# Self-attention: mask and scores of the next pair ahead of the products with the values

**Profiler page.** How to read it: one execution, slowest core, us unless ns; L and a number is a source line. 1 busy time by engine, 2 the same in 40 slices (tenths; PEclk the granted TensorE clock), 3 DMA queues, 4 the chain that set the end, 5 groups by cost and what they waited for, 6 DMA issues and landing times.

```text
span 352.6 us, 8709 instructions
## 1 busy us (share of the span) xinstructions
PE 314.4 (89%) x2990; PEld 264.8 (75%) x3001; DVE 264.4 (75%) x736; ACT 223.4 (63%) x447; POOL 173.0 (49%) x214
## 2 busy tenths in 40 slices
PE   8899899999999978889898967569998999999991
PEld 4588788888878856667677745128998999999991
DVE  3598877878768886789899875977688788766730
ACT  2467668576587667474544664402598988999770
POOL 2667856427254163334433324641456866685423
PEclk9999999999999999999999998999999999999997
DMA  6925425144162003920000011003628866966122
GB/s 206 366 59 148 64 92 149 7 146 96 53 156 37 22 0 127 337 76 17 31 30 15 31 46 45 1 2 85 216 39 275 233 194 211 302 167 176 17 30 30
DMA packets 28175, 38.22 MB, mean 108 GB/s; under 512 B 5168, under 2 KB 21680, under 8 KB 28144
## 3 DMA queue, kind: packets, MB, share of 16 engines
q1 hardware_dynamic: 25168, 33.88, 31.3%
q0 software_dynamic: 2976, 3.93, 6.1%
HBM read 33.60 MB, written 4.21 MB: 107 GB/s over the span
## 4 chain that ended last, share of the span: by engine, by line
PE 47%; DVE 16%; issue 13%; ACT 11%; DMA 5%; POOL 5%; POOLq 1%; SPq 0%; ACTq 0%; DVEq 0%
ACT hid_h L1542 4%; ACT bank L1543 4%; PE bank L845 3%; PE bank L482 3%; PE bank L493 3%; DMA shared<-rstd_dram 3%; PE bank L846 3%; PE bank L847 3%; PE bank L505 3%; DVE over L1160 3%; PE bank L459 2%; PE bank L830 2%; PE bank L832 2%; PE bank L831 2%; PE bank L418 2%
## 5 line engine op out<-in xcount | busy, mean ns | idle before, releaser
L1751 POOL DMA_INDIRECT out<-y,tok_out x16 | 29.8, 1863 | 34.0 <-ACT y L1513 31.8
L845 PE MATMUL bank<-w_h,hid_h 128*128 128x256 f32 x128 | 37.4, 292 | 2.2 <-DVE hid_l L1237 2.2
L1237 DVE TENSOR_TENSOR hid_l<-bank,hid_h 128x512 fp32r<-128x512 f32 x32 | 22.1, 692 | 21.8 <-ACT bank L1543 21.7
L1542 ACT ACTIVATE hid_h<-bank,b 128x256 fp32r<-128x256 f32 x64 | 33.0, 515 | 6.0 <-PE bank L832 5.7
L1319 ACT ACTIVATE arena<-arena,nmx 128x256 f32<-128x256 f32 x64 | 29.1, 502 | 11.8 <-DVE nmx L954 11.7
L830 PE MATMUL bank<-exT_h,w_h 128*128 128x256 f32 x128 | 36.3, 283 | 0.0
L846 PE MATMUL bank<-w_l,hid_h 128*128 128x256 f32 x128 | 35.7, 279 | 0.0
L847 PE MATMUL bank<-w_h,hid_l 128*128 128x256 f32 x128 | 35.6, 279 | 0.0
L831 PE MATMUL bank<-exT_l,w_h 128*128 128x256 f32 x128 | 35.6, 278 | 0.0
L832 PE MATMUL bank<-exT_h,w_l 128*128 128x256 f32 x128 | 35.6, 278 | 0.0
L1543 ACT ACTIVATE bank<-bank,b 128x256 f32<-128x256 f32 x64 | 31.6, 494 | 0.0
(11 more groups left out here) (252 smaller groups left out, 969.7 us busy)
## 6 DMA issues: line engine op xcount, KB each, us to landing
shared<-in_w SPq DMA_DIRECT2D x16, 1024.0 KB, 9.0
shared<-in_ctxT SPq DMA_DIRECT2D x8, 512.0 KB, 7.1
shared<-in_ctx SPq DMA_DIRECT2D x8, 512.0 KB, 6.2
shared<-rstd_dram SPq DMA_DIRECT2D x7, 256.0 KB, 5.3
b<-in_b SPq DMA_DIRECT2D x8, 128.0 KB, 3.8
out<-x SPq DMA_DIRECT2D x8, 128.0 KB, 1.7
h_dram<-hh SPq DMA_DIRECT2D x8, 128.0 KB, 1.7
arena<-in_x SPq DMA_DIRECT2D x1, 640.0 KB, 8.8
```

Source lines behind the costliest of these rows:

```text
L845: mm(to, hid_h[:, f, cols], w2_h[u][:, f, :], start=(f == 0), stop=False)
L1237: v.tensor_tensor(hid_l[:, fs, :], bank[k][:, :].rearrange("p (f n) -> p f n", f=2), hid_h[:, fs, :].bitcast(FP32), ALU.subtract).then_inc ...
L1542: a.activation(hid_h[:, f, :], features, ACT.Gelu, bias=bias)
L1751: g.indirect_dma_start(out[:, :], bass.IndirectOffsetOnAxis(ap=tok_out[u][q][:, :], axis=0), y[u][q][:, :], None, compute_op=ALU.add).then ...
```

**Old kernel.**

- median of 3 runs: 355.53 us
- the profiled execution: 354.45 us, span 352.6 us
- granted TensorE clock, mean: 0.989
- busy in the span: PE 314.4 us (89%), DVE 264.4 us (75%), ACT 223.4 us (63%), POOL 173.0 us (49%)
- from 185.8 to 195.3 us (one pair): PE 8.54 us, DVE 8.67 us, ACT 4.37 us, POOL 3.86 us of 9.50 us

**Task.**

```python
qkv = (x @ W_qkv + b_qkv).reshape(b, s, h, 3 * hd)      # b=16, s=64, h=16, hd=16
q, k, v = qkv[..., :hd], qkv[..., hd:2 * hd], qkv[..., 2 * hd:]
logits = jnp.einsum('bshd,bkhd->bhsk', q, k) / np.sqrt(hd)
logits = jnp.where(mask[None, None, :, :], -jnp.inf, logits)   # mask: k_pos > q_pos
attn = jax.nn.softmax(logits, axis=-1)
out = jnp.einsum('bhsk,bkhd->bshd', attn, v).reshape(b, s, d)
return out @ W_out + b_out
```

**Modification.** TensorE alone is reordered. `attn_scores(n + 1)` is issued in step n, between `ao_project(n - 1)` and `attn_values(n)`; before, the same work was the first of step n+1. Pair 0's scores are issued at the start of step 0. All other engines keep their order, and no buffer is added.

```diff
             def attn_end(n, u):
 
-                attn_scores(n)
                 ao_transpose(n - 1)
                 prob_transpose_attn(n, 0)
                 ao_project(n - 1)
...
                 if not proj:
                     attn_end(n, u)
                     return
-                attn_scores(n)
+                if not post:
+                    attn_scores(0)
                 if second:
                     h_transpose(n - 2, u)
...
                 prob_transpose_attn(n, 1)
                 if post:
                     ao_project(n - 1)
+
+                attn_scores(n + 1)
                 pe.wait_ge(av_set, n + 1)
                 at_least(pe, ao_step, 2 * n)
```

**Outcome.** The edit cost 1.9% of the run time.

| | before | after |
|---|---|---|
| median | 355.32 us (354.77 to 355.6, 4 runs) | 362.24 us (360.42 to 363.62, 4 runs) |
| ratio | | 1.019, 95% interval 1.0159 to 1.0222 |
| the profiled execution | 354.45 us, span 352.6 us | 363.41 us, span 361.7 us |
| mean granted TensorE clock | 0.989 | 0.970 |

The four runs after the change took 363.41, 363.62, 361.06 and 360.42 us at mean granted clocks of 0.970, 0.975, 0.985 and 0.984: the two with the lower clock are the two longer ones.

A forecast was written before the change was run, and what follows sets the result against it. It took the bound to be the chain from products through VectorE's attn_norm and hh to TensorE's L651. Five boundaries (3.75 us), the first (1.1 us) and the last (0.7 us) summed to 5.5 us: 361.0 us, range 358.5 to 362.8.

The forecast's parts named there:

- Scores that are ready sooner gain nothing: On VectorE in the attention stage: earlier scores save no time, as their row maxima stand behind attn_norm.
- hh loses its stretch beside GpSimd's hid_l: On VectorE before TensorE's L651: hh would no longer overlap hid_l and take 0.41 us, not 0.81 us.
- 0.75 us later at each of five middle boundaries: TensorE's L651 between pairs: late products delay attn_norm and hh (done near 186.55 against 185.80), 3.75 us over five boundaries.
- the first boundary: First of seven boundaries between pairs: TensorE must wait for the block keys, shifting everything after by about 1.1 us.
- the last (0.7 us): Last of seven boundaries between pairs: the maxima wait for attn_norm 0.7 us more.
- 0.4 us returned at five boundaries if attn_norm stays in the wait for f_rstd: Rival at five boundaries: early products, hh escaping hid_l, 0.4 us back each, ending at 353.5 us; chance of faster 0.05.

**Why the prediction was right in direction and range, and where its sum was wrong.**

**The cause.** The kernel got slower because mask and scores, put ahead of the products of probabilities and values, push the products back by 1.46 us, and VectorE, which works its list in order, has `attn_norm` (which needs the products) ahead of hh (the normalised rows, whose transpose is TensorE's first work in the next step). The reciprocal of attn_norm waited 7.5 us in all for the products, which it had not done before, and TensorE's waits for hh rose from 3.4 to 6.3 us. With the mask alone ahead and the scores behind the products the kernel took 354.62 us, as before the change (ratio 0.9981, 0.9946 to 1.0016); so it is the 1.1 us of scores, added to the 0.43 us of mask, that exceeds the slack. That the place of attn_norm carries the cost is shown by four kernels, with either order on TensorE and either order on VectorE: over the five middle boundaries between pairs, at full clock, the new TensorE order took 2.17 us more (47.85 to 50.02 us) with attn_norm ahead of hh, and 0.52 us less (50.18 to 49.66 us) with hh ahead of attn_norm. The longer waits had a second effect, of about the same size: TensorE's granted clock fell twice in the stage.

**"Scores that are ready sooner gain nothing": right.** The row maxima, which read the scores, stand behind attn_norm on VectorE. Nothing was saved: the distance from the start of the output projection to the transpose of hh grew from 4.23 to 4.69 us.

**"hh loses its stretch beside GpSimd's hid_l": right.** Before, hh ran beside hid_l, a subtraction on GpSimd, and was stretched by it; after, it took 0.40 us and not 0.81 us, which hides part of the delay. The Trainium skill, "SBUF — State Buffer", section "SBUF: two separate sides", calls the port pair that VectorE and GpSimd share an exclusive lock: of a GpSimd operation and a VectorE operation in a two-port mode or with two SBUF inputs, the one that starts first has the pair for its whole instruction, and the other is fully blocked. No run here shows whether hh is such an operation. The trace shows the stretch, but less than a full block: before the change hh started 0.06 us behind a hid_l of 0.72 us and ended 0.15 us behind its end. A full block would have put its end about 0.4 us behind, an estimate from the 0.41 us that hh takes alone.

**"0.75 us later at each of five middle boundaries": mis-sized.** It was 0.46 us at the one that was read, and 2.17 us over the five (0.43 us each) where 3.75 us had been put. The products started 1.46 us later, not 1.56, and attn_norm began 1.17 us behind their start, where the forecast had about 1.3 us: 1.13 us of products and 0.2 us for the hand-over to VectorE. The hand-over measured 0.04 us. The terms for the first boundary (1.1 us, where the scores must wait for the block keys) and the last (0.7 us) came out at 1.06 and 0.52 us. In the table the stretches run from one projection of q and k to the next; "at full clock" is the changed kernel with idle matmuls in TensorE's wait for hh:

| stretch | before | changed, at full clock | changed | foreseen |
|---|---|---|---|---|
| first boundary | 10.65 us | 11.71 us (+1.06) | 11.72 us | +1.1 |
| five middle ones | 47.85 us | 50.02 us (+2.17) | 52.92 us | +3.75 |
| last projection to last products | 11.81 us | 12.33 us (+0.52) | 12.32 us | +0.7 |
| stage | 70.31 us | 74.06 us (+3.75) | 76.96 us (+6.65) | +5.5 |

The timed runs of the kernel with idle matmuls give a ratio of 1.0072 (1.0044 to 1.0099), that is 1.6 to 3.5 us with 2.5 us in the middle; so the order alone costs some 2.5 to 3.75 us and not 5.5 us.

**The term that was missing: the clock.** The prediction named none. In the profiled execution the granted clock fell to 0.58 and 0.57 over two stretches of 4 us, right behind stretches of 3 us with TensorE busy for 1.51 and 1.40 us; those two pairs took 11.7 us each and not the 10.1 and 10.4 us that they take at full clock, 2.9 us together. Four idle matmuls per step, put into the wait, kept the clock full in the stage and brought the kernel from 362.24 to 357.66 us, although hh still ended every wait. All ten of its runs were shorter than all four of the changed kernel. So a clock cost is shown. What is not shown is a rule for when the clock falls: in the same execution a wait of 1.70 us, with TensorE busy for 1.30 of 3 us, was not followed by a drop. The Trainium skill, "TensorE: Matmul & The Clock Gate", section "What's actually happening", says that the array's clock is passed at half rate by default and that activity is what releases it; the experiment agrees, since useless activity was enough. The direction and the path were foreseen, but the closeness of the total, 362.24 us against 361.0 us, is luck: an order cost that was put too high stands beside a clock cost that was not counted.

**"0.4 us returned at five boundaries if attn_norm stays in the wait for f_rstd": did not happen.** f_rstd is the factor from GpSimd that hh needs. That way to a faster kernel asked for products early enough for attn_norm to end before f_rstd came; they were 1.46 us later. It was also put too high: before the change hh took 0.81 us at only three of the five boundaries, 0.56 us at one and 0.41 us at one, so some 1.35 us and not 2.0 us could have come back.

**Moving hh ahead of attn_norm is no repair.** In the changed kernel this gave 359.58 us, less than 362.24 us but more than the 355.13 us of the kernel before. The wait for the products was gone from hh, but attn_norm then stood in VectorE's working time ahead of the maxima, and the five middle pairs took 50.50 us against 50.41 us with idle matmuls and the old order on VectorE. What it gained over the changed kernel is the clock, which stayed full over these boundaries. The same order in the kernel before took 357.84 us (three of four runs at 355.97 to 358.94 us, one at 361.46 us).

**What stays open.** The profiled execution after the change also reached the stage 2.5 us later, at 140.67 us, with a granted clock of 0.58 from 12 to 15 us. The change did not cause that: the changed kernel with idle matmuls and the one with hh ahead of attn_norm, whose work up to there is the same, were there at 138.55 and 138.27 us, with the clock full from 12 to 15 us, against 138.16 us before. The kernel before was not run with idle matmuls, so the split between order and clock is less sure in the timed runs than in the traces: the medians give 2.5 us to the order and 4.6 us to the clock, the traces 3.75 and 2.9 us in the stage. And it stays open why some waits were followed by a drop of the clock and others of the same length or longer were not.

**What to carry to other kernels.**

Before work is moved ahead of something on an in-order engine, ask who waits for what is pushed back, and measure that consumer's slack in the trace: here it was about half a microsecond (the reciprocal of attn_norm started 0.54 us behind the end of the products), so the mask of 0.43 us was free, and mask and scores together, 1.46 us, were not. Work that becomes ready sooner is worth nothing while its consumer's place in its own list comes behind the thing delayed. And when a reorder lengthens TensorE's idle stretches, a clock term belongs in the sum; a few idle matmuls in the wait are a cheap test of it, and here took 4.6 of the 6.9 us away.

**What the runs showed of the hardware that I had not expected.**

The clock came down behind waits of little over a microsecond. Of the five waits for hh in the profiled execution after the change, those of 1.29 and 1.60 us were followed by a drop and the three of 1.14 us were not. But the length of the wait does not decide it: the wait of 1.70 us at the first boundary of the same execution was not followed by a drop, nor was one of 1.49 us for hh in the old kernel with hh ahead of attn_norm. Counted from products to products, pairs took 11.71 and 11.67 us with a drop and 9.97 to 9.99 us without. A drop lasted about 4 us at a granted clock of 0.57 to 0.58 and cost 1.3 to 1.6 us each, measured against the same pairs with the wait filled (10.08 and 10.39 us). It was not the same in every execution: the mean clocks of four runs were 0.970 to 0.985, and their times 363.6 to 360.4 us.
